# A transformer tower in one launch: new instruction orders, weight rows spread by TensorE, and a rearranged causal attention

## The diff under test

- At the start, the two rows of the type table and the last row of the input weight are loaded into one partition and spread over 128 partitions by a matmul with a column of ones; before, two DMAs spread them. The subtraction of that last row (`centre_w`) moves behind the first norm of the first tile.
- In the first phase every engine's one order of calls becomes three (filling, stages, draining). The second norm's scaling (`normalise2`) moves to the next stage; in the filling order of GpSimd `rstd2` stands ahead of `first_ahead`, a batch of four gathers.
- In the causal attention the probabilities are weighed on GpSimd instead of DVE; both copies of transposed probabilities are on DVE (one was on ACT); the output product alternates halves of the output rows; the third expert's outputs of the two sequences lie in the two halves of the rows, so that their projections use the two halves of TensorE's rows; the bias is added by GpSimd in the second phase; the calls are in a new order, with one more stage.

The diff's core (the orders of the first phase are shown for GpSimd's filling and the start of DVE's only):

```diff
@@ -317,10 +325,10 @@
         pV = [psC, psD]
 
         pS = [psB[:, 0:2 * P], psS[:, 0, 0:2 * P], psS[:, 1, 0:2 * P]]
-        pP = [psC, psD]
+        pP = [psT[:, 1, :], psD]
         pY0 = psT[:, 0, 0:2 * P]
-        pY1 = psA[0:HD, 0:2 * P]
-        pR = psT[:, 1, 0:2 * C]
+        pY1 = psA[:, 0:P]
+        pR = psAC[:, :, P:P + C]
...
-            sp.dma_start(type_tab[:].rearrange("p a c -> p (a c)"),
-                         type_emb.rearrange("a c -> (a c)").partition_broadcast(P)).then_inc(s_tabs, 16)
+            sp.dma_start(type_row[:], type_emb.rearrange("a c -> (a c)").unsqueeze(0)).then_inc(s_rows, 16)
+            sp.dma_start(wl_row[:], w_in[C - 1, :].unsqueeze(0)).then_inc(s_rows, 16)
...
-            sp.dma_start(wl_f[:].rearrange("p a n -> p (a n)"), w_in[C - 1, :].partition_broadcast(P)).then_inc(s_win, 16)
...
-                if s == 1:
+            def filling(s, b, on):
+                if on(1):
+                    rows_ahead(s - 1, 1 - b)
+                if on(3):
+                    unit_lo(s - 3, 1 - b)
+                if s == 2:
                     mask_rows(0)
-                if s == 2:
-                    mask_rows(1)
-                if on(0):
-                    rstd1(s, b)
+                if on(0):
+                    rstd2(s, b)
+                if on(1):
+                    squares(s - 1, 1 - b)
+                if on(0):
+                    word_ahead(s, b)
                 if s == 0:
                     first_ahead()
+                if s == 3:
+                    mask_rows(1)
+                if on(-1):
+                    rstd1(s + 1, 1 - b)
...
                 wait(pool, q_rs, 2 * u + 1)
                 pool.tensor_tensor(p_rs[b][:], p_ve[b][:], minus_half[:, 0:2], ALU.pow).then_inc(q_rs, 1)
 
+            def add_bias(u, b):
+                if u == 0:
+                    pool.wait_ge(s_wbp, 16)
...
+                if on(3):
+                    add_bias(s - 3, 1 - b)
...
+            def p_weigh(u, b):
+                wait(pool, q_fc, 2 * u + 2)
+                pool.tensor_tensor(p_ex[b], p_ex[b], p_fc[b][:].unsqueeze(2).broadcast_to([P, 2 * E, P]), ALU.mult).then_inc(q_pn, 1)
+
+            def stages3(s, b, on):
+                if on(0):
+                    p_weigh(s, b)
+
+            pairs(stages3, -1, U + 4)
...
             def centre_w():
 
-                dve.wait_ge(s_win, 16 * 6)
-                dve.tensor_tensor(wi_f[:], wi_f[:], wl_f[:], ALU.subtract).then_inc(s_wc, 1)
+                dve.wait_ge(s_win, 16 * 5)
+                dve.wait_ge(s_wsp, 1)
+                dve.tensor_tensor(wi_f[:], wi_f[:], psAC[:, :, 0:QV], ALU.subtract).then_inc(s_wc, 1)
                 for p in range(2):
                     rows = slice(p * CB, (p + 1) * CB - 1)
-                    dve.tensor_tensor(wi_r[rows, :], wi_r[rows, :], wl_f[rows, p, :], ALU.subtract).then_inc(s_wc, 1)
+                    dve.tensor_tensor(wi_r[rows, :], wi_r[rows, :], psAC[rows, p, 0:QV], ALU.subtract).then_inc(s_wc, 1)
 
             tables()
...
-            def stages(s, b, on):
+            def filling(s, b, on):
+                if s == 1:
+                    early_setup()
+                if on(3):
+                    norm_last(s - 3, 1 - b)
+                if s == 1:
+                    centre_w()
...
+                if on(6):
+                    attn_out(s - 6, b)
+                if on(1):
+                    normalise2(s - 1, 1 - b)
+                if on(0):
+                    embed_stats(s, b)
...
                 wait(dve, q_pv, u - 1)
-                dve.tensor_copy(p_pt[b][:, 3:6, :].rearrange("p a n -> p (a n)"), pP[1][:, 0:3 * P]).then_inc(q_pd, 1)
+                for i in range(2):
+                    wait(dve, q_pT, 2 * u + i + 1)
+                    dve.tensor_copy(p_pt[b][:, 3 * i:3 * i + 3, :].rearrange("p a n -> p (a n)"), pP[i][:, 0:3 * P]).then_inc(q_pd, 1)
 
...
                 if u == 0:
                     dve.wait_ge(q_gd, 15)
+                wait(dve, q_pn, u - 1)
                 dve.tensor_tensor(p_fc[b][:], p_ri[b][:], g_w[:, 2 * E * u:2 * E * (u + 1)], ALU.mult).then_inc(q_fc, 1)
-                wait(dve, q_fc, 2 * u + 2)
-                dve.tensor_tensor(p_ex[b], p_ex[b], p_fc[b][:].unsqueeze(2).broadcast_to([P, 2 * E, P]), ALU.mult).then_inc(q_pn, 1)
...
+                dve.tensor_copy(p_yt[b][:, 1, 0:P], pY1).then_inc(q_yd, 1)
 
             def p_residual(u, b):
                 wait(dve, q_pr, u + 1)
                 if not isinstance(u, int) or u >= 2:
                     wait(dve, s_out[b], (u - b) * 8)
-                dve.tensor_tensor(p_o[b], pR.rearrange("p (a n) -> p a n", a=2), hb[:, bass.ds(2 * u, 2), :], ALU.add).then_inc(q_o, 1)
+                wait(dve, q_hb, u + 1)
+                dve.tensor_tensor(p_o[b], pR, hb[:, bass.ds(2 * u, 2), :], ALU.add).then_inc(q_o, 1)
...
-                if on(0):
-                    p_max(s, b, 0)
+                if on(2):
+                    p_ptcopy(s - 2, b)
+                if s == 1:
+                    gate_weights()
+                if on(1):
+                    p_weigh(s - 1, 1 - b)
+                if on(3):
+                    p_residual(s - 3, 1 - b)
+                if on(0):
+                    p_max(s, b, 1)
                 if s == 0:
                     gate_probs()
                 if on(0):
-                    p_max(s, b, 1)
+                    p_max(s, b, 2)
                 if s == 0:
                     gate_keep()
-                if on(1):
-                    p_ptcopy(s - 1, 1 - b)
-                if on(0):
-                    p_max(s, b, 2)
-                if on(2):
-                    p_residual(s - 2, b)
-                if s == 0:
-                    gate_weights()
-                if on(0):
-                    p_weigh(s, b)
-                if on(1):
-                    p_ytcopy(s - 1, 1 - b)
+                if on(2):
+                    p_ytcopy(s - 2, b)
+                if on(-1):
+                    p_max(s + 1, 1 - b, 0)
 
             gate_softmax()
-            unrolled(stages3, U, 2)
+            pairs(stages3, -1, U + 4)
...
+            keep_warm(psT[:, 0, :], 20)
+            pe.wait_ge(s_orow, 1)
+            pe.wait_ge(s_rows, 32)
+            pe.matmul(psB[:, 0:2 * C], one_row[:], type_row[:], start=True, stop=True).then_inc(s_tsp, 1)
+            for p in range(2):
+                m = pe.matmul(psAC[:, p, 0:QV], one_row[:], wl_row[:, p * QV:(p + 1) * QV], start=True, stop=True)
+            m.then_inc(s_wsp, 1)
+            keep_warm(psT[:, 0, :], 40)
...
@@ -1205,6 +1408,7 @@
                 wait(pe, s_v, t)
                 if t == 0:
                     pe.wait_ge(s_one, 2)
...
             def p_pv(u, b):
-                wait(pe, q_pa, u + 1)
-                wait(pe, q_pd, u + 1)
+                wait(pe, q_pd, 2 * u + 2)
                 wait(pe, q_yt, u)
                 wait(pe, q_yd, u)
-                for e in range(E):
-                    for a in range(2):
-                        col = slice(a * P, (a + 1) * P)
+                wait(pe, q_o, u)
+                for a in range(2):
+                    col = slice(a * P, (a + 1) * P)
+                    for e in range(2):
                         k = E * a + e
-                        o = pY1[:, col] if e == 2 else pY0[HD * e:HD * (e + 1), col]
-                        m = pe.matmul(o, v_all[:, 2 * E * u + k, :], p_pt[b][:, k, :], start=True, stop=True)
+                        pe.matmul(pY0[HD * e:HD * (e + 1), col], v_all[:, 2 * E * u + k, :], p_pt[b][:, k, :], start=True, stop=True)
+                for a in range(2):
+                    k = E * a + 2
+                    m = pe.matmul(pY1[HD * a:HD * (a + 1), :], v_all[:, 2 * E * u + k, :], p_pt[b][:, k, :], start=True, stop=True)
                 m.then_inc(q_pv, 1)
 
             def p_project(u, b):
@@ -1414,29 +1695,28 @@
                 wait(pe, q_yd, u + 1)
                 wait(pe, q_o, u)
                 for a in range(2):
-                    for c, rows in ((0, P), (1, HD + 1)):
-                        m = pe.matmul(pR[:, a * C:(a + 1) * C], p_yt[b][0:rows, c, a * P:(a + 1) * P], wp_f[0:rows, c, :],
-                                      start=(c == 0), stop=(c == 1))
+                    pe.matmul(pR[:, a, :], p_yt[b][:, 0, a * P:(a + 1) * P], wp_f[:, 0, :], start=True, stop=False, skip_group_check=True)
+                for a in range(2):
+                    r = slice(HD * a, HD * (a + 1))
+                    m = pe.matmul(pR[:, a, :], p_yt[b][r, 1, 0:P], wp_f[r, 1, :], start=False, stop=True, skip_group_check=True)
                 m.then_inc(q_pr, 1)
 
...
             def stages3(s, b, on):
                 if on(0):
-                    p_scores(s, 0)
                     p_scores(s, 1)
-                if s < 2:
-                    keep_warm(psA, 14)
-                if on(1):
-                    p_pT(s - 1, 1 - b)
-                if on(0):
```

(227 more changed lines are left out.)

213 lines of the change are left out of this document (139 added, 74 removed).

## The computation

```python
h = layernorm(word_emb[ids] + type_emb[types] + pos_emb[pos]) * gamma + beta      # 2048 tokens x 192
x = layernorm(h)
q, k, v = split(x @ in_proj_weight.T + in_proj_bias)
attn = softmax(normalize(q) @ normalize(k).T * exp(logit_scale))                  # over 16 sequences, per position
h = h + (attn @ v * head_scale) @ out_w.T + out_b
x = layernorm(h)
w_e = softmax of the two largest of softmax(relu(x @ Wg1 + bg1) @ Wg2 + bg2)
for e in range(3):
    att = softmax(causal(q[e] @ k[e].T * scale))      # 128 x 128 per sequence
    ys[e] = att @ v[e]
out = h + concat(ys * w_e) @ Wp + bp
```

## Baseline

| what | value |
|---|---|
| time, median of 3 (lowest to highest) | 278.32 us (277.84 to 279.41) |
| time of the profiled execution, its span | 276.05 us, 274.3 us |
| PE (TensorE matmul) busy | 217.0 us, 79% |
| DVE busy | 197.3 us, 72% |
| ACT (ScalarE) busy | 161.8 us, 59% |
| POOL busy | 118.8 us, 43% |
| mean granted TensorE clock | 0.923 of full |
| chain that ended last, by engine | DVE 33%, PE 27%, issue 15%, POOL 12%, ACT 6%, DMA 4% |

### Its profile

One profiled execution on the slowest core, in us unless ns is written; L12 is line 12 of the kernel. 1 busy time (PEld: TensorE's weight loads), 2 busy tenths in 40 slices (PEclk: granted clock), 3 DMA queues, 4 the chain that ended last, 5 costly groups with the idle time before them and its releaser, 6 DMA issues.

```text
span 274.3 us, 6580 instructions
## 1 busy us (share of the span) xinstructions
PE 217.0 (79%) x2211; PEld 154.0 (56%) x2211; DVE 197.3 (72%) x626; ACT 161.8 (59%) x461; POOL 118.8 (43%) x188
## 2 busy tenths in 40 slices
PE   5202856879888889888889888799798877999985
PEld 5101323445555556555556554547788866888874
DVE  7644477899999999999997764136567527778772
ACT  0100223687777777777778876204988894666650
POOL 5367589677677777676542135012332310000000
PEclk9955555799999999999999999799999999999999
DMA  4832011111212112211100000000000000011011
GB/s 98 260 55 50 0 29 32 15 33 29 45 29 45 29 33 45 45 30 32 20 12 17 18 14 21 24 18 0 2 0 1 2 1 2 0 41 48 30 61 57
DMA packets 11499, 9.09 MB, mean 33 GB/s; under 512 B 3142, under 2 KB 10922, under 8 KB 11466
## 3 DMA queue, kind: packets, MB, share of 16 engines
q0 software_dynamic: 3024, 3.25, 6.4%
q1 hardware_dynamic: 7450, 4.92, 6.2%
q10 hardware_dynamic: 992, 0.51, 0.9%
HBM read 5.32 MB, written 1.77 MB: 26 GB/s over the span
## 4 chain that ended last, share of the span: by engine, by line
DVE 33%; PE 27%; issue 15%; POOL 12%; ACT 6%; DMA 4%; SPq 1%; POOLq 0%; DVEq 0%; ACTq 0%
PE psT L1418 4%; DVE nwt_y L934 4%; DVE nmx L962 4%; POOL rs L475 4%; DVE xn L912 3%; DMA wl_f<-in_w_in 3%; POOL word L430 3%; DVE xn L913 2%; PE psT L1365 2%; PE psS L1388 2%; DVE ssq L919 2%; PE psD L1275 2%; PE psS L1298 2%; PE psT L1409 2%; PE psAC L1218 1%
## 5 line engine op out<-in xcount | busy, mean ns | idle before, releaser
L962 DVE TENSOR_REDUCE nmx<-psS 128x4 f16<-128x512 f32 x48 | 32.9, 686 | 8.8 <-PE psS L1244 7.7
L637 ACT ACTIVATE et<-psT 128x512 f32<-128x512 f32 x48 | 28.9, 603 | 8.4 <-PE psT L1262 7.9
L627 ACT ACTIVATE qkt<-psB 128x512 f16<-128x512 f16 x48 | 28.5, 595 | 4.5 <-PE psB L1233 3.6
L430 POOL DMA_INDIRECT word<-pos_type_d,ids_c x15 | 24.7, 1646 | 2.9 <-issue 2.9
L1218 PE MATMUL psAC<-wi_f,xt 128*128 128x288 f32 x64 | 23.4, 496 | 1.5 <-ACT xt L589 1.5
L1208 PE MATMUL psAC<-ident,xn 128*128 128x128 f32 x16 | 5.2, 323 | 20.2 <-DVE xn L913 19.4
L1233 PE MATMUL psB<-ident_h,qks 128*128 128x128 f16 x192 | 19.7, 227 | 1.6 <-POOL qks L515 1.6
L1275 PE MATMUL psD<-et,vaug 128*32 128x128 f32 x384 | 20.4, 285 | 0.3 <-ACT et L637 0.3
L473 POOL TENSOR_TENSOR ve<-mv,eps 128x1 f32<-128x1 f32 x32 | 7.2, 224 | 30.0 <-DVE mv L907 15.5
L475 POOL TENSOR_TENSOR rs<-ve,minus_half 128x1 f32<-128x1 f32 x32 | 18.1, 565 | 2.5
L1261 PE MATMUL psT<-nmt,mm_lhs 64*128 64x128 f16 x192 | 16.8, 220 | 2.4 <-ACT et L637 1.5
(11 more groups left out here) (216 smaller groups left out, 644.6 us busy)
## 6 DMA issues: line engine op xcount, KB each, us to landing
hb<-h1t SPq DMA_DIRECT2D x16, 96.0 KB
out<-sq SPq DMA_DIRECT2D x8, 192.0 KB, 2.0
wi_f<-in_w_in SPq DMA_DIRECT2D x1, 288.0 KB
wl_f<-in_w_in SPq DMA_DIRECT2D x1, 288.0 KB
word<-in_word_emb,ids_w POOLq DMA_INDIRECT x16, 2.8
word<-pos_type_d,ids_c POOLq DMA_INDIRECT x15, 3.5
type_tab<-in_type_emb SPq DMA_DIRECT2D x1, 192.0 KB, 4.9
pos_type_d<-pos_type ACTq DMA_DIRECT2D x1, 192.0 KB, 5.8
```

What stands on the lines that cost most here:

```text
L430: pool.indirect_dma_start(word[:, t, :], None, pos_type_d, bass.IndirectOffsetOnAxis(ids_c[:, t:t + 1].bitcast(U32), 0), compute_op=ALU.ad ...
L627: act.activation(qkt[b][:, g, :, :].rearrange("p a n -> p (a n)"), trb, ACT.Copy).then_inc(s_qkt, 1)
L637: act.activation(et[b][:, 2 * g:2 * g + 2, :, :].rearrange("q j p c -> q p j c"), psT[:, :, 0:2 * P].rearrange("q p (j c) -> q p j c", j=2 ...
L962: dve.tensor_reduce(dst, psS[:, :, 0:2 * P].rearrange("q p (j c) -> q p j c", j=2), AX.X, ALU.max, negate=True).then_inc(s_mx, 1)
```

## A guess before measuring

Three stretches with different limits: filling by waits, steady tiles by VectorE, causal attention by TensorE. Gains of 5 + 2 + 5.5 us, less 1 latency and 0.5 bias, make 11 us: 278.32 to 267.3 us, range 261 to 273.

## Timing with the edit

Run time went down by 5.4%.

The changed kernel takes 262.95 us (median of 4 runs, 262.06 to 263.89) against 278.08 us (275.80 to 279.41) before: the ratio is 0.946, with a 95% interval of 0.939 to 0.954. The two traced executions have spans of 274.3 and 261.8 us, so the traces account for 12.5 of the 15.1 us; the traced run of before was one of its faster ones.

What follows compares the result with a forecast made beforehand.

Steps and rivals of the forecast that it cites:

- the steady tiles: First phase, full pipeline: VectorE's work unchanged, better order wins at most 0.34 us of 8.16 per tile; 2 us over ten.
- the causal attention: Last phase, TensorE the limit: 0.7 us less per pair of 4.71 us, 5.5 us for eight, minus 1 us latency.
- Filling: Start of first phase: waits for weight row and inverse root leave the first tile's path; 5 of some 9 us kept.
- Draining: End of the first phase, as its pipeline empties: left unchanged, no gain or loss counted.
- Second phase: Phase between the first phase and causal attention: adding the bias on GpSimd may cost 0.5 us.
- The projection: Causal attention, TensorE: third expert's two half-row products side by side save about a quarter of 1.47 us, 0.35 us per pair.
- The output product: Causal attention, TensorE: about 1.0 us per pair should fall to 0.65 when halves alternate.
- The weighing on GpSimd: Causal attention: weighing moved off VectorE should take about 1.7 us on GpSimd, which fits into a pair's time.
- the latency of 1 us: Causal attention: moving the weighing to GpSimd costs about 1 us once.
- The other side: Causal attention: GpSimd limits a pair, weighing above 2 us, pair 5.2 us, longer first-phase drain; 281 us; slower given 0.07.

## Review

### Why the prediction was near, and which of its steps failed

Forecast were 267.3 us, 261 to 273; measured were 262.95. The forecast was a sum of terms for the stretches of the kernel, and two of them were mis-sized in opposite directions: the steady tiles gave 4.6 us more than counted, the causal attention 2.5 us less. That the sum came near, 11 us forecast, 12.5 in the traces and 15.1 by the medians, is in part luck.

**The main cause of the 15 us is the steady tile of the first phase, and there the step failed.** The first phase takes 16 tiles of 128 tokens through a pipeline. The prediction held that VectorE's work stays the same and that at most its idle time, 0.34 us of 8.16 per tile, can be won; it counted 2 us. In the traces one tile fell by 0.87 us, and eight tiles in a row by 6.61 us. VectorE's busy time in these eight fell by the same 6.61 us, with 194 instructions in either kernel. What failed is reading busy time as work. Three of VectorE's instructions were stretched by GpSimd's elementwise instructions beside them: 0.57, 0.59 and 0.82 us in the old order, 0.33, 0.33 and 0.17 us in the new one. They are short where GpSimd issues a gather or works on one element per partition. With only VectorE's order changed in the old kernel, its busy time per tile fell from 7.82 to 7.10 us, but a tile only to 7.76 us, as VectorE then waited 0.45 us for TensorE. With one transpose of TensorE moved besides, so that it does not wait for the later operand, a tile took 7.39 us and the launch 268.25 us, a ratio of 0.964 (0.959 to 0.969). These two moves alone give 9.7 us by the medians, where the whole change gives 15.1; the traces show 6.9 us of the 9.7 in the first phase behind its first tile.

The Trainium skill, page "SBUF — State Buffer", section "SBUF: two separate sides", says that VectorE and GpSimd share a pair of ports of SBUF, the on-chip memory, under an exclusive lock that is held for a whole instruction; on VectorE's side it concerns the modes that use two ports, and instructions with two SBUF inputs against a GpSimd instruction that reads SBUF. The trace agrees: 24 elements took 0.82 us beside squares of 0.82 us, and 0.17 us elsewhere.

**Filling: right in size.** The prediction kept 5 us of about 9 that leave the first tile's path, by a later subtraction of a weight row on VectorE and by GpSimd's inverse square root going ahead of a batch of gathers. The first tile's scaling by that root came 7.8 us earlier and its residual sum 4.35 us; in another execution with the same orders the residual came 6.1 us earlier, so the size holds to about 2 us. That the inverse root goes ahead of the gathers explains a part: with the gathers put back ahead of it the kernel took 265.64 us, 2.7 us more, and the first residual came 1.2 us later. The share of the weight row spread by TensorE and of the later subtraction was not measured.

**Draining: right within what one trace shows.** It was left unchanged, and from the ninth to the sixteenth tile's residual sum the two traces differ by 0.06 us (42.77 and 42.71); with the same orders other executions took 1.1 us less (old, 41.69 us) and 1.3 us less (new, 41.45 us).

**Second phase: right.** Adding the bias on GpSimd was given 0.5 us, and the phase became 0.48 us longer.

**Causal attention: the mechanism was right, the size was not.** The prediction said that TensorE is the limit, and that the work on a pair of sequences falls from 4.71 to 4.0 us. TensorE is the limit: with the projection's two products over half of the rows left out, a pair fell from 4.48 to 3.92 us. But the pair fell by 0.23 us and not 0.7. The projection was to lose 0.35 us by two products over half of TensorE's rows, side by side; it lost 0.12, as these two took 0.53 us and the two full ones 0.75, so that they ran far from side by side. The output product was to lose 0.35 us and lost 0.22, all of it in the third expert's part, whose two sequences now lie in two halves of the output rows (0.54 to 0.32 us); the first two experts took 0.48 us in either order, so alternating halves gave nothing there. The prediction had spread the product evenly, from a row of 0.67 us for the first two experts that overlaps what follows. The two scores in a row took 0.11 us more, on the second of them, which now stands ahead of the output product. The Trainium skill, page "TensorEngine Tiling (Array Packing)", section "Key Properties", says that a change of tiling mode drains the engine; the traces fit that, but no run here isolates its cost: TensorE's weight loads stand idle for 0.17 to 0.33 us wherever full and half-size products follow each other, four times per pair in the changed kernel and twice before, and the timelines show no such gap elsewhere in a pair. The weighing on GpSimd took 1.47 us where 1.7 were estimated, and the latency of 1 us did not show: the phase reached its first residual after 13.55 us instead of 13.74. The phase fell by 1.97 us where 4.5 were counted. With the changed second and third phase alone put into the old kernel, it took 277.53 us, ratio 0.998 (0.995 to 1.002), instead of the 4 us that were forecast.

**The other side.** The way to 281 us, with GpSimd as the link in a pair's loop, did not come about: its 1.47 us of weighing lie in a pair of 4.48 us.

### What to carry to other kernels

A busy time is not the work. Before a busy engine is called the limit, compare an instruction's time in the busy stretch with the same instruction's time elsewhere; if a small one takes as long as a neighbour on GpSimd, the order decides. Moving it beside a gather, and VectorE's work that reads PSUM (TensorE's output memory) beside GpSimd's elementwise instructions, can give the time back. After such a move look at once for the engine that waits for the moved result, and move its call too; here that wait took 0.32 of 0.72 us. Half-row products are sized from a measured pair of them, not from half of the full one.

### What the runs showed of the hardware that was not expected

The stretching needs certain instructions. With VectorE's order alone changed, statistics (0.35 us), a reciprocal (0.20 us), and a product and a sum that read PSUM (0.36 us each) ran beside the same GpSimd subtractions and squares at their usual times.

The granted clock of TensorE differs between executions of the same code, and up to 3 us of the first phase go with it. The changed kernel and the one without half-row products have the same code there, and up to 50 us their busy times agree to 0.3 us in every 5. Two stretches of the changed kernel:

```profile
45.00:50.00 5.00, 3.70 (x46) 1.96 (x45) 4.85 (x15) 2.59 (x7) 3.96 (x7) 0.82 0.14 20
50.00:55.00 5.00, 5.00 (x46) 3.25 (x43) 4.88 (x18) 3.55 (x8) 4.04 (x6) 0.52 0.20 36
```

and the same stretches of the other:

```profile
45.00:50.00 5.00, 3.71 (x48) 2.03 (x49) 4.84 (x15) 2.67 (x7) 3.96 (x7) 0.81 0.14 20
50.00:55.00 5.00, 4.05 (x52) 2.40 (x48) 4.93 (x14) 3.66 (x9) 4.44 (x6) 1.00 0.21 37
```

After 3.7 us of matmuls in 5 us, one execution was granted about the lower level (1.2 GHz) for the next stretch and TensorE was busy throughout; the other had the full 2.4 GHz. The first residual then stood at 65.82 and 64.07 us, 1.75 us apart, and the ninth still so. Another 1.27 us came in the draining, where from 145 to 150 us the one was granted 0.66 and the other 1.00, after 3.11 and 2.83 us of matmuls in the 5 us ahead. The last residual of the first phase stood at 167.13 and 164.11 us. So filling and draining, where engines are half empty, are not to be judged to better than 1 to 2 us each from one trace of each kernel.
